# Logits first in the sort stage, an early list of expert blocks, and a down product with tokens as rows

## The chip, the cores and the metric
One core of one Trainium2 chip runs the whole program. The metric is device time in microseconds, the median of the runs of one kernel. Five engines work from queues of their own, in order: PE (TensorE, matmuls; PEld are its weight loads), DVE (VectorE), ACT (ScalarE), POOL (GpSimd) and SP (SyncE, which only issues DMAs here). They wait for each other by semaphores. TensorE's clock is granted at one of two levels, 1.2 and 2.4 GHz; 1.00 in the profile is the higher.

## The reference
Two decoder layers over x of 128 sequences, 64 tokens, 128 features (8192 tokens in all), float32:

```
x = x + xattn0(layernorm(x), ctx)      # 16 heads of 8, relative bias
x = x + moe0(layernorm(x))             # 15 experts, 3 of them a token, and 2 shared blocks
x = x + xattn1(layernorm(x), ctx)
x = x + moe1(layernorm(x))             # 16 experts, 2 of them a token, and a shared one
```

The first expert layer is what the change is about. With `F = 128`:

```
scores = softmax(xt @ gate_w.T); topk_w, topk_idx = top_k(scores, 3)
topk_w = topk_w / (sum(topk_w) + 1e-20)
h = xt @ fc1_w[e].T + fc1_b[e];  xh, g = h[:F], h[F:]
y_e = (gelu(g) * xh * mult[e]) @ fc2_w[e].T + fc2_b[e]
out = sum over the 3 experts of topk_w * y_e, + the shared block with its own bias
```

## The kernel before
The program is a row of stages, and each engine's queue is written out by hand.

1. Attention 0 (to about 390 us).
2. The sort stage, `expert_sort`, 16 groups (`FG`) of 512 tokens (`FT` = 4 tiles of 128). A group g makes the router's logits, the softmax, the top three and each token's place in its expert's list in DRAM (`sorted`); GpSimd then writes the group's normalised rows there with 12 indirect DMAs (L2155). In the same group stands the shared expert (two blocks b: `gate`, `up`, `multiply`, then `down`, `copy_y`, `back_y`, `add_residual`), and the keys and values of attention 1 for two chunks of 256 tokens (`second_keys`: `turn`, `copy`, `values`, `place`; `project`, `high`, `low`, `stack0`, `stage0`, `stack1`, `stage1`; `now` = 2g, `was` = 2g - 1). Within it, `route_scores`, `route_top`, `route_marks` turn logits into marks (DVE), `rank` counts them (PE, L1850), `place_rows` makes the addresses (DVE, to L2071), `statistics` and `normalise` are the layer norm of group g + 2. ScalarE loads a table before the exponential of the softmax (L1941) and again before gelu (L1937).
3. The page stage, `expert_pages`. A page is 512 rows of `sorted` that belong to one expert; there are 62 (`PAGES`). `page_table` (DVE, from `mem.base`) makes the list of pages, one transpose (L2278) turns it, a copy (L2379) puts it into `rows`, from which SP and GpSimd read the address of each load. Page n: SP loads x (L2213), GpSimd the expert's weights (L2416, row of gate, up and down, 128 columns each, and 4 columns of biases and mult) and multiplies down's weights by mult (L2420); PE transposes x (L2244), `gate` (L2252), `up` (L2258), `down` (L2266); ScalarE copies the transposed x (L2301), makes gelu (L2307) and copies y with its bias as a column (L2314); PE transposes y back (L2274); DVE multiplies (L2336) and copies y (L2343), and SP stores it to `paged` (L2218). PE's order for page n is x transposes of n + 2, gate of n + 1, y transposes of n - 1, up of n + 1, down of n. At n = 58 SP's queue holds the first loads of attention 1 (`beside`), ahead of the store of page 57.
4. Attention 1 begins with gathers from `paged` (L926, about 921 us), then the second expert layer.

The order that the diff rearranges, for TensorE in the sort stage:

```
            gate(g, 0)
            if g:
                keys["tensor"](pe, "project", was)
            up(g, 0)
            gate(g, 1)
            keys["tensor"](pe, "turn", now)
...
            up(g, 1)
            if more:
                logits(g + 1)
            keys["tensor"](pe, "values", now)
```

## Time and profile before

| | us |
|---|---|
| median of 3 runs | 1788.97 (1783.59 to 1789.99) |
| profiled execution | 1780.69 |
| its span, first to last instruction | 1779.0 |
| TensorE busy | 1568.3 (88%) |
| VectorE busy | 1280.8 (72%) |
| ScalarE busy | 1058.3 (59%) |
| GpSimd busy | 945.8 (53%) |
| mean granted TensorE clock | 0.955 |

The busy shares are means over stages that differ. A time in a row below is the microsecond from the span's start; "x4" counts instructions that the view merged; what stands in square brackets behind a row is the engine's idle time before it and what ended it.

### The profile page before, as it was taken

The numbers are of one execution on the slowest core, as the hardware profiler recorded it, in microseconds if no ns is written. First come the engines' busy times: TensorE is split into PE (matmuls) and PEld (weight loads), VectorE is DVE, ScalarE is ACT, GpSimd is POOL, SyncE is SP. The second block draws the span as 40 slices with busy tenths as digits, with TensorE's granted clock in tenths as the row PEclk, the third lists the DMA queues.
The fourth block names the chain that finished last, engine by engine and source line by source line (L and its number), as shares of the span: only waits on it lengthen the run. The fifth ranks groups of instructions, "written<-read, shape, count | busy, mean of one in ns | idle before, by whom it ended". The sixth has DMA issues, their size and how long they took to land. (4 is left out here: it accounts for less than half of the span.)

```text
span 1779.0 us, 42898 instructions
## 1 busy us (share of the span) xinstructions
PE 1568.3 (88%) x13077; PEld 1223.5 (69%) x13077; DVE 1280.8 (72%) x3581; ACT 1058.3 (59%) x1937; POOL 945.8 (53%) x1075
## 2 busy tenths in 40 slices
PE   7999999977777885999945888888789999999998
PEld 6888888865555553555524777777667777777776
DVE  3999999987666652554425898988767878787775
ACT  3777777754545553555524777777656565656564
POOL 4444444427767762333337777777135555555554
PEclk9999999989988997999976999999889999999999
DMA  2433333545656555777753676667510101010100
GB/s 79 101 97 94 94 94 98 125 147 197 209 202 211 204 200 176 212 212 207 213 141 98 183 196 197 184 193 197 160 46 19 37 18 36 18 35 18 35 12 25
DMA packets 187059, 223.31 MB, mean 126 GB/s; under 512 B 22432, under 2 KB 138784, under 8 KB 186816
## 3 DMA queue, kind: packets, MB, share of 16 engines
q1 hardware_dynamic: 170688, 184.39, 34.6%
q0 software_dynamic: 16256, 37.51, 8.0%
q8 instruction: 56, 0.92, 0.2%
q14 instruction: 59, 0.48, 0.1%
HBM read 117.75 MB, written 87.29 MB: 115 GB/s over the span
## 5 line engine op out<-in xcount | busy, mean ns | idle before, releaser
L1597 POOL TENSOR_TENSOR ff_hl<-probs,ff_hh 128x512 fp32r<-128x512 f32 x128 | 166.5, 1301 | 197.9 <-ACT ff_hh L1301 197.9
L2155 POOL DMA_INDIRECT sorted<-s_xn,s_posu x192 | 185.8, 968 | 85.8 <-issue 53.1
L926 POOL DMA_INDIRECT parts<-paged,slot_now x192 | 186.3, 970 | 72.9 <-issue 53.3
L623 ACT ACTIVATE probs<-probs 128x1024 f32<-128x1024 f32 x128 | 137.3, 1073 | 107.4 <-DVE probs L784 100.2
L463 PE MATMUL bank<-qk,wd 128*128 128x256 f32 x768 | 144.3, 311 | 40.6 <-DVE qk L746 29.8
L489 PE MATMUL bank<-kst,qst 128*128 128x256 f32 x1024 | 164.6, 304 | 5.9 <-DVE probs L784 4.7
L1295 ACT ACTIVATE probs<-bank 128x512 f32<-128x512 f32 x176 | 105.2, 598 | 89.3 <-PE bank L1167 85.9
L502 PE MATMUL bank<-ident,probs 128*128 128x128 f32 x1024 | 138.2, 279 | 14.5 <-ACT probs L623 13.5
L489 PEld LDWEIGHTS bank<-kst,qst 128*128 128x128 f32 x1024 | 140.2, 195 | 15.1 <-issue 6.8
L463 PEld LDWEIGHTS bank<-qk,wd 128*128 128x128 f32 x768 | 106.6, 195 | 63.6 <-issue 36.9
L630 ACT COPY probsT<-bank 128x512 f32<-128x512 f32 x256 | 138.8, 598 | 10.6 <-PE bank L502 5.8
L894 POOL TENSOR_TENSOR probs<-probs,rowmax 128x512 f32<-128x512 f32 x64 | 69.9, 1093 | 117.8 <-DVE rowmax L776 117.8
L502 PEld LDWEIGHTS bank<-ident,probs 128*128 128x128 f32 x1024 | 115.9, 143 | 23.9 <-issue 13.8
L2416 POOL DMA_DIRECT2D p_w<-in_wpage x62 | 35.9, 579 | 151.0 <-issue 151.0
L1301 ACT CAST ff_hh<-probs 128x512 fp32r<-128x512 f32 x128 | 79.1, 618 | 60.7 <-DVE probs L1502 34.4
L2343 DVE COPY p_y<-bank 128x512 f32<-128x512 f32 x62 | 42.9, 692 | 99.9 <-PE bank L2274 91.3
L2314 ACT ACTIVATE probsT<-bank,p_w 128x512 f32<-128x512 f32 x62 | 42.6, 688 | 96.2 <-PE bank L2266 96.2
L1495 DVE TENSOR_TENSOR probsT<-bank,probs 128x512 f32<-128x512 f32 x88 | 60.4, 687 | 52.2 <-PE bank L1167 25.6
L1687 PE MATMUL bank<-qk,wd 128*128 128x256 f32 x256 | 51.4, 328 | 50.9 <-DVE qk L1715 48.0
L1710 ACT CAST kstage<-bank 128x512 fp32r<-128x512 f32 x64 | 37.5, 586 | 96.8 <-PE bank L1687 83.7
L1495 DVE TENSOR_TENSOR xcT<-bank,probs 128x512 f32<-128x512 f32 x88 | 60.5, 687 | 46.8 <-PE bank L1167 28.2
L518 PE MATMUL bank<-probsT,vst 128*32 128x64 f32 x4096 | 89.1, 225 | 5.6 <-ACT probsT L630 3.9
(277 smaller groups left out, 4503.0 us busy)
## 6 DMA issues: line engine op xcount, KB each, us to landing
kst<-kstage SPq DMA_DIRECT2D x128, 128.0 KB
vals<-vst SPq DMA_DIRECT2D x32, 512.0 KB, 3.9
keys<-kstage SPq DMA_DIRECT2D x32, 512.0 KB, 3.5
kst<-keys SPq DMA_DIRECT2D x128, 128.0 KB
vst<-vals SPq DMA_DIRECT2D x32, 512.0 KB
p_x<-sorted SPq DMA_DIRECT2D x62, 256.0 KB, 2.7
paged<-p_y SPq DMA_DIRECT2D x62, 256.0 KB, 3.6
p_w<-in_wpage POOLq DMA_DIRECT2D x62, 194.0 KB, 3.7
```

The lines of the kernel that those rows point to most:

```text
L463: last = nc.tensor.matmul(out, mem.stack[:, i, part, 2 * (n % 2) + jj, :], mem.qk[:, part, i * AN:(i + 1) * AN], start=(part == 0), stop=( ...
L489: last = nc.tensor.matmul(scores[:, j * 256:(j + 1) * 256], mem.qst[:, g.u, j * AT + t, b, :], mem.kst[:, g.u, :, j, t * P + b * S:t * P + ...
L502: last = nc.tensor.transpose(pT_ps[:, hp * P:(hp + 1) * P], mem.probs[:, t, hp * P:(hp + 1) * P], mem.ident[:])
L518: last = nc.tensor.matmul(o_ps[32 * (hp % 4):32 * (hp % 4) + 32, col + b * S:col + (b + 1) * S], mem.vst[:, g.u, (2 * t + b) * HP + hp, :] ...
L623: nc.scalar.activation(mem.probs[:, t, :], mem.probs[:, t, :], ACT.Exp).then_inc(exp_done, 1)
L630: nc.scalar.copy(mem.probsT[:, half, :], pT_ps[:, half * 512:(half + 1) * 512]).then_inc(pT_ready, 1)
L926: nc.gpsimd.indirect_dma_start(out=mem.parts[:, h.u, t, k, :], out_offset=None, in_=dram["paged"], in_offset=bass.IndirectOffsetOnAxis(ap= ...
L1295: nc.scalar.activation(activated[:, n], gate_ps[n], act_fn).then_inc(act_done, 1)
L1301: nc.scalar.copy(hh[b % LAG], hid[:, n]).then_inc(h_hi, 1)
L1495: nc.vector.tensor_tensor(product[n], up_ps[n], activated[:, n], ALU.mult)\
L1597: nc.gpsimd.tensor_tensor(hl[b % LAG], hid[:, n], hh[b % LAG].bitcast(F32), ALU.subtract).then_inc(h_lo, 1)
L2155: nc.gpsimd.indirect_dma_start(out=dram["sorted"], in_=xn[:, g % RING, t, :], in_offset=None, out_offset=bass.IndirectOffsetOnAxis(ap=posu ...
```

## The change
It has three parts, and some moves that go with them.

- Page stage: `down` uses the hidden tile as the stationary operand in four blocks of 128 tokens, so that y comes out with tokens as rows; `back_y` and ScalarE's `copy_y` are gone; VectorE's `copy_y` adds the bias, which now stands in every partition's row of `wpage` (`WROW` from 388 to 515 columns). The weights' loads go from GpSimd's queue to SP's. The transposed x has two PSUM banks, y three buffers, and x uses the sort stage's buffers.
- List of pages: the three constants are loaded at the end of attention 0, the table is made by VectorE in group 14 and read out in group 15. SP starts the page stage with three weight loads.
- Sort stage: a new order in the queues of all four engines; `logits(g + 1)` and the exponential come first in a group, x is transposed two groups ahead, `rank` and the chunks move. The three one-hot operations and the three products with the ranks are each one operation. `second_keys` counts on attention's semaphores (the same waits with other numbers).

The orders of the sort stage's loops (TensorE, ScalarE, VectorE), and SP's:

```diff
@@ expert_sort sync
             keys["sync"](sp, "load", 2 * g + 3)
+            keys["sync"](sp, "store_keys", 2 * g)
+            keys["sync"](sp, "store_values", 2 * g + 1)
             store(g)
             if g + RING < FG:
                 load(g + RING)
-            keys["sync"](sp, "store_values", 2 * g + 1)
-            keys["sync"](sp, "store_keys", 2 * g)
@@ expert_sort tensor
         logits(0)
+        transpose_x(1)
+        rank(0)
         for g in range(FG):
             more = g + 1 < FG
-            if g == 0:
-                rank(0)
             now, was = 2 * g, 2 * g - 1
             if more:
-                transpose_x(g + 1)
+                logits(g + 1)
             gate(g, 0)
             if g:
-                keys["tensor"](pe, "project", was)
+                keys["tensor"](pe, "stack0", was)
             up(g, 0)
+            keys["tensor"](pe, "turn", now)
             gate(g, 1)
-            keys["tensor"](pe, "turn", now)
-            if g:
-                keys["tensor"](pe, "stack0", was)
-            up(g, 1)
-            if more:
-                logits(g + 1)
-            keys["tensor"](pe, "values", now)
             if g:
                 keys["tensor"](pe, "stack1", was)
-            down(g)
+            keys["tensor"](pe, "values", now)
+            if more:
+                rank(g + 1)
+            if g == FG - 1:
+                listing["tensor"](pe)
+            up(g, 1)
             keys["tensor"](pe, "project", now)
             keys["tensor"](pe, "turn", now + 1)
+            down(g)
             keys["tensor"](pe, "stack0", now)
-            if more:
-                rank(g + 1)
             keys["tensor"](pe, "values", now + 1)
+            keys["tensor"](pe, "stack1", now)
+            if g + 2 < FG:
+                transpose_x(g + 2)
             back_y(g)
-            keys["tensor"](pe, "stack1", now)
-        keys["tensor"](pe, "project", AG - 1)
+            keys["tensor"](pe, "project", now + 1)
@@ expert_sort scalar
         exponentials(0)
+        copy_xT(1)
         for g in range(FG):
             more = g + 1 < FG
+            now, was = 2 * g, 2 * g - 1
+            if g:
+                keys["scalar"](act, "high", was)
             if more:
-                copy_xT(g + 1)
-            now, was = 2 * g, 2 * g - 1
+                exponentials(g + 1)
             activate(g, 0)
             if g:
-                keys["scalar"](act, "high", was)
+                keys["scalar"](act, "stage0", was)
+            keys["scalar"](act, "copy", now)
             activate(g, 1)
-            keys["scalar"](act, "copy", now)
-            if g:
-                keys["scalar"](act, "stage0", was)
-            if more:
-                exponentials(g + 1)
             if g:
                 keys["scalar"](act, "stage1", was)
-            copy_y(g)
             keys["scalar"](act, "high", now)
             keys["scalar"](act, "copy", now + 1)
+            copy_y(g)
             keys["scalar"](act, "stage0", now)
             keys["scalar"](act, "stage1", now)
+            if g + 2 < FG:
+                copy_xT(g + 2)
@@ expert_sort vector
-            multiply(g, 0)
-            if g + 2 < FG:
-                statistics(g + 2)
             if g:
                 keys["vector"](dve, "low", was)
-            multiply(g, 1)
             if more:
                 route_scores(g + 1)
-            keys["vector"](dve, "place", now)
+            multiply(g, 0)
             if more:
                 route_top(g + 1)
                 route_marks(g + 1)
+            if g + 2 < FG:
+                statistics(g + 2)
+            keys["vector"](dve, "place", now)
+            if g == FG - 1:
+                listing["rows"](dve)
+            if more:
+                place_rows(g + 1)
+            if g == FG - 2:
+                listing["vector"](dve)
+            multiply(g, 1)
             keys["vector"](dve, "low", now)
+            keys["vector"](dve, "place", now + 1)
             if g + 2 < FG:
                 normalise(g + 2)
-            if more:
-                place_rows(g + 1)
             add_residual(g)
-            keys["vector"](dve, "place", now + 1)
```

The merged operations and the page stage:

```diff
-            for k in range(KTOP):
-                nc.vector.tensor_tensor(onehot[:, :, k, :], mem.iota[:].unsqueeze(1).to_broadcast([P, FT, NE]),
-                                        rows(which[:, :, k:k + 1], NE), ALU.is_equal)
+            nc.vector.tensor_tensor(onehot[:].rearrange("p t k e -> p (t k) e"), ...)
@@ expert_pages sync
+        def load_weights(n):
+            if n >= RING:
+                sp.wait_ge(y_ready, ONE + n - RING + 1)
+                sp.wait_ge(hidden, TWO + n - RING + 1)
+            row = sp.value_load(rows[0:1, n:n + 1], min_val=0, max_val=(EXPERTS[0] - 1) * P)
+            sp.dma_start(w[:, n % RING], dram["wpage"][bass.ds(row, P), :]).then_inc(w_loaded[n % RING], 16)
...
+        sp.wait_ge(chain, LISTED)
+        for n in range(RING - 1):
+            load_weights(n)
...
             if n:
                 store(n - 1)
+            if n + RING - 1 < PAGES:
+                load_weights(n + RING - 1)
@@ expert_pages tensor
-                pe.wait_ge(yT_ready, ONE + n - 1)
-            nc.tensor.matmul(y_ps[n % 2][:, :], w[:, n % RING, 2 * P:3 * P], hid[:, n % 2], start=True, stop=True)\
-                .then_inc(down_done, 1)
+                pe.wait_ge(y_ready, ONE + n - 1)
             for t in range(FT):
+                last = nc.tensor.matmul(y_ps[n % 2][:, t * P:(t + 1) * P], hid[:, n % 2, t * P:(t + 1) * P],
+                                        w[:, n % RING, 2 * P:3 * P], start=True, stop=True)
+            last.then_inc(down_done, 1)
...
-            if n:
-                back_y(n - 1)
@@ expert_pages vector
         def copy_y(n):
-            dve.wait_ge(y_back, ONE + n + 1)
+            dve.wait_ge(down_done, ONE + n + 1)
...
+            bias = w[:, n % RING, WBIAS + 3:WROW].unsqueeze(1).to_broadcast([P, FT, D])
+            nc.vector.tensor_tensor(y[:, n % YRING], y_ps[n % 2][:, :].rearrange("p (t d) -> p t d", t=FT), bias, ALU.add)\
+                .then_inc(y_ready, 1)
```

## Rows read from the trace of the kernel before

**Rows 1.** Busy us (and instructions) per engine, clock, DMA share, GB/s, by stretch.
```profile
462.00:479.00 17.00, 13.29 (x78) 9.12 (x78) 10.24 (x52) 6.84 (x13) 10.79 (x12) 0.80 0.58 205
...
780.00:840.00 60.00, 60.00 (x246) 33.37 (x246) 29.68 (x55) 32.64 (x54) 20.33 (x34) 1.00 0.72 212
```

**Rows 2.** Timeline of TensorE over one page: start us, us, instruction.
```profile
762.22 0.60 PE L2244 MATMUL bank<-ident,p_x 128*128 128x128 f32 x4
...
763.51 0.60 PE L2274 MATMUL bank<-ident,probsT 128*128 128x128 f32 x4
763.95 1.02 PE L2258 MATMUL bank<-xcT,p_w 128*128 128x512 f32 x2
...
765.67 0.60 PE L2244 MATMUL bank<-ident,p_x 128*128 128x128 f32 x4
```

**Rows 3.** Timeline of TensorE: x transposes of the sort stage's groups, first and last.
```profile
392.34 1.11 PE L1832 MATMUL bank<-ident,s_xn 128*128 128x128 f32 x4
...
643.22 0.60 PE L1832 MATMUL bank<-ident,s_xn 128*128 128x128 f32 x4
```

**Rows 4.** Page, costliest groups: GpSimd's scatters, busy us, mean ns, idle before.
```profile
L2155 POOL DMA_INDIRECT sorted<-s_xn,s_posu x192 | 185.8, 968 | 85.8 <-issue 53.1
```

**Rows 5.** Timeline of one group of the sort stage, VectorE and ScalarE.
```profile
532.60 0.22 DVE L2059 TENSOR_TENSOR s_ranks<-bank,base 128x64 f32<-128x64 f32 x1 [0.32 <-PE bank L1852]
...
533.94 0.69 DVE L2085 TENSOR_TENSOR s_xnew<-bank,s_x 128x512 f32<-128x512 f32 x1
...
536.66 0.69 ACT L1937 ACTIVATE probs<-bank,s_bsh 128x512 f32<-128x512 f32 x1
...
538.78 0.87 DVE L1989 BATCH_NORM_STATS2 s_st<-s_x 128x6 f32<-128x128 f32 x4 [0.59 <-DMA s_x<-x]
...
540.18 0.48 DVE L1715 SCALAR_TENSOR_TENSOR qk<-bank,bqk,qk 128x256 fp32r<-128x256 f32 x1
...
542.28 1.28 ACT L1941 ACT_TABLE_LOAD   x1
542.41 0.75 DVE L2078 SCALAR_TENSOR_TENSOR probs<-bank,s_bsh,probs 128x512 f32<-128x512 f32 x1 [1.75 <-PE bank L1865]
...
543.83 0.86 DVE L1728 TENSOR_TENSOR vst<-bank,bv 64x256 f32<-64x256 f32 x2
...
544.72 0.41 DVE L2024 MAX8 s_top<-s_pexp 128x8 f32<-128x16 f32 x4
...
547.96 0.48 DVE L1715 SCALAR_TENSOR_TENSOR qk<-bank,bqk,qk 128x256 fp32r<-128x256 f32 x1
...
548.36 1.11 DVE L2005 TENSOR_SCALAR s_xn<-s_x,s_mv,s_rstd 128x128 f32<-128x128 f32 x4
```

**Rows 6.** Timeline of TensorE: one group's logits, 8 weight loads, 8 short matmuls.
```profile
542.21 0.96 PE L1841 MATMUL bank<-s_gateT,o_sb 128*128 128x15 f32 x8
```

**Rows 7.** SP's x loads: first four, one later, and issue to landing of all.
```profile
688.62 3.63 SPq L2213 DMA_DIRECT2D p_x<-sorted  x4
...
763.67 0.33 SPq L2213 DMA_DIRECT2D p_x<-sorted  x1
...
DMA to landing us min/median/max: 2.5/2.7/4.8
```

**Rows 8.** Timeline of the end of the page stage, SP, VectorE, GpSimd.
```profile
896.46 0.43 SPq L367 DMA_DIRECT2D wq<-in_wq  x1
...
904.33 14.80 SPq L2218 DMA_DIRECT2D paged<-p_y  x5
...
912.53 0.69 DVE L2343 COPY p_y<-bank 128x512 f32<-128x512 f32 x1 [8.58 <-DMA paged<-p_y]
...
921.64 1.07 POOL L926 DMA_INDIRECT parts<-paged,slot_now  x1 [15.63 <-DMA paged<-p_y]
```

**Rows 9.** Timeline between sort stage and page stage, SP and TensorE.
```profile
679.78 0.43 SPq L2220 DMA_DIRECT2D p_thr<-in_thr  x1
...
691.47 0.87 PE L2244 MATMUL bank<-ident,p_x 128*128 128x128 f32 x3 [4.25 <-DMA p_x<-sorted]
```

More of the change, by code:

```diff
@@ L45 @@
 WBIAS = 3 * P
-WROW = WBIAS + 4
+WROW = WBIAS + 3 + D
 def add(k, n):
@@ L2062, in place_rows @@
             dve.wait_ge(place, PLACE * h + 1)
-            for k in range(KTOP):
-                last = nc.vector.tensor_tensor(spots[:, :, k, :], onehot[:, :, k, :], ranks[:], ALU.mult)
-            last.then_inc(place, 1)
+            nc.vector.tensor_tensor(spots[:], onehot[:], ranks[:].unsqueeze(2).to_broadcast([P, FT, KTOP, NE]), ALU.mult)\
+                .then_inc(place, 1)
             dve.wait_ge(place, PLACE * h + 2)
@@ L2162, in expert_sort @@
             "sorted": [(scattered[i], 16 * FT * KTOP * ((FG - i + RING - 1) // RING)) for i in range(RING)],
-            "padded": (padded, 16 * ne), "placed": (place, PLACE * FG), "keys": keys_done, "shared": shared}
+            "tables": (tables, 16 * 5), "padded": (padded, 16 * ne), "placed": (place, PLACE * FG), "keys": keys_done, "shared": shared,
+            "rows": [xn[:, i] for i in range(RING)] + [x[:, 0]]}
     return dict(sync=sync, tensor=tensor, scalar=scalar, vector=vector, gpsimd=gpsimd), done
@@ L2206, in expert_pages, with load_constants, turn_table, list_rows @@
     CHAIN, LISTED = 11, 12
+    def load_constants(sp):
+        sp.dma_start(thr[:], dram["thr"]).then_inc(tables, 16)
+        sp.dma_start(below[:].rearrange("p e f -> p (e f)"), dram["below"]).then_inc(tables, 16)
+        sp.dma_start(pidx[:], dram["pidx"]).then_inc(tables, 16)
+    def turn_table(pe):
+        pe.wait_ge(chain, CHAIN)
+        nc.tensor.transpose(mem.banks[2][0:32, 0:P], page[:], mem.ident[:]).then_inc(turned, 1)
+    def list_rows(dve):
+        dve.wait_ge(turned, 1)
+        nc.vector.tensor_copy(rows[:], mem.banks[2][0:32, 0:P]).then_inc(chain, 1)
     def sync(sp, beside):
@@ L2225, in sync @@
             sp.wait_ge(s, v)
-        sp.wait_ge(chain, LISTED)
         for n in range(RING + 2):
@@ L2410, in gpsimd @@
     def gpsimd(pool, beside):
-        def load(n):
-            if n >= RING:
-                pool.wait_ge(yT_ready, ONE + n - RING + 1)
-                pool.wait_ge(hidden, TWO + n - RING + 1)
-            row = pool.value_load(rows[0:1, n:n + 1], min_val=0, max_val=(EXPERTS[0] - 1) * P)
-            pool.dma_start(w[:, n % RING], dram["wpage"][bass.ds(row, P), :]).then_inc(w_loaded[n % RING], 16)
         def scale(n):
@@ L2421, in scale @@
                                     w[:, n % RING, WBIAS + 2:WBIAS + 3], None, ALU.mult).then_inc(w_scaled, 1)
-        pool.wait_ge(chain, LISTED)
-        for n in range(RING - 1):
-            load(n)
         for n in range(PAGES):
             scale(n)
-            if n + RING - 1 < PAGES:
-                load(n + RING - 1)
-    done = {"paged": [(stored[i], 16 * (PAGES // 2)) for i in range(2)], "slots": (compact, 4 * FG)}
-    return dict(sync=sync, tensor=tensor, scalar=scalar, vector=vector, gpsimd=gpsimd), done
+    done = {"paged": [(stored[i], 16 * ((PAGES - i + YRING - 1) // YRING)) for i in range(YRING)], "slots": (compact, 4 * FG)}
+    page_list = dict(sync=load_constants, tensor=turn_table, vector=page_table, rows=list_rows)
+    return dict(sync=sync, tensor=tensor, scalar=scalar, vector=vector, gpsimd=gpsimd), done, page_list
 def decoder_kernel(nc, dram, out):
@@ L2470, in decoder_kernel @@
         keys, keys_done = second_keys(nc, shared, mem, dram)
-        f0, x2_ready = expert_sort(nc, ctx, held, mem, dram, x1, x2, x1_ready["group"], keys, keys_done)
-        p0, paged = expert_pages(nc, ctx, held, mem, dram, x2_ready)
+        listing = {}
+        f0, x2_ready = expert_sort(nc, ctx, held, mem, dram, x1, x2, x1_ready["group"], keys, keys_done, listing)
+        p0, paged, page_list = expert_pages(nc, ctx, held, mem, dram, x2_ready)
+        listing.update(page_list)
         held.close()
@@ L2586, in layout @@
     n = EXPERTS[0]
-    columns = np.stack([bias_gate[:n], bias_up[:n], mult[:n], a["L0_ffn_fc2_b"]], 2)
-    t["wpage"] = np.concatenate([blocks[:n].reshape(n, P, 3 * P), columns], 2).reshape(n * P, WROW)
+    columns = np.stack([bias_gate[:n], bias_up[:n], mult[:n]], 2)
+    down_bias = np.tile(a["L0_ffn_fc2_b"][:, None, :], (1, P, 1))
+    t["wpage"] = np.concatenate([blocks[:n].reshape(n, P, 3 * P), columns, down_bias], 2).reshape(n * P, WROW)
     t["wsh"] = blocks[n:].transpose(1, 0, 2, 3).reshape(P, -1)
```

171 lines of the change are left out of this document (77 added, 94 removed).

## Prediction
> **What bounds the kernel now.** I read the page of the profile first: TensorE is the busiest engine over the whole span, so the two stages that the diff touches have to be read apart. The table of stages comes next [rows 1]. In the page stage (62 expert blocks, "pages", 691 to 919 us) TensorE is busy all the time at the full clock and the DMA engines are busy 0.72 of it. In the sort stage (392 to 680 us) it is busy 13.3 of 17 us, at a mean clock of 0.80 in that slice, so something else paces it.
>
> The TensorE timeline shows one page as a closed cycle: x transposes at 762.22, next page's x transposes at 765.67, so 3.45 us a page. In it 763.51 to 763.95 are the four transposes of y, 0.44 us, and from 763.95 two matmul groups fill the 1.72 us to 765.67, 0.86 us each [rows 2]. Four groups make it: x transposes 0.43, gate, up and down 0.86 each, y transposes 0.43. Nothing waits. Page stage: bound by TensorE's instruction stream.
>
> The sort stage repeats a group of 512 tokens. The x transposes of consecutive groups (15 in all; the first and the last stand there) start at 392.34 and 643.22, 14 groups apart: 17.92 us a group [rows 3]. GpSimd's floor is lower: 12 scatters of 0.97 us with some 0.3 us before each are 15.2 us, and one small operation stands between them; taken as long as a scatter (an estimate) that is 16.45 us [rows 4]. So the group is paced by a chain through TensorE, ScalarE and VectorE. Walked with the durations of the timeline [rows 5] in the old queue order, it is: transposes 0.6, ScalarE's copy 0.6, table load 1.3, gelu 0.7, multiply 0.8, statistics 1.4 and low part 0.5 on VectorE (to 6.0), stack0 0.6 and up 1.1 (7.7), logits 0.9, values 0.6 (9.1), place 0.9, the routing operations 3.2, low part 0.5 (13.7), then on TensorE stack0, rank, values, y transposes, stack1, 2.7: 16.4 us. The measured 17.9 is 1.5 more, for waits on DMAs and stretches at half clock.
>
> **The change, part by part.**
>
> *Down product with tokens as rows.* Removed per page: one down product (two passes of 512 columns, 0.86 us), four y transposes (0.44), ScalarE's copy with bias and VectorE's copy. Added: four products of 128 columns, each in two passes, so 8 weight loads and 8 short matmuls, and one VectorE addition. The nearest row for 8 weight loads with short matmuls is the logits burst: 8 in 0.96 us with its drain, some 0.11 each [rows 6], so 0.86 to 0.90 us. The addition reads PSUM and SBUF over 128x512, as the residual addition does in 0.69 us [rows 5]; VectorE then has 0.75 + 0.69 and at most 0.7 of slot compaction in 3 us. ScalarE has 1.3 us a page left. TensorE's cycle becomes 0.43 + 3 x 0.86 = 3.01; I take 3.05 for the 0.11 spacing. Ends: 3.01, and 3.45 if another resource takes over. The second PSUM bank for x only takes away a wait that costs nothing in the steady cycle.
>
> *Weights move from GpSimd's queue to SP's, and grow* from 194 to 258 KB a page (the bias as 128 columns in every row). SP then issues per page an x load, a y store and a weight load. An x load costs SP 1.10 us (four in 3.63 [rows 7]), since it reads the block's row first; a weight load has the same form; the store 0.4. That is 2.6 us, under 3.05, so SP is no bound, with 0.4 spare. In time: x load leaves 1.45 us after the x transposes start (763.67 against 762.22 [rows 2, 7]) and ends 0.33 later, the store follows at 1.9 (y is ready at 1.1), the weight load leaves at 3.1. Its page's gate starts two cycles and 0.4 later, so the landing may take 2 x 3.05 + 0.3 - 3.1 = 3.3 us. The 256 KB x loads on that queue land in 2.5 to 4.8 us, median 2.7 [rows 7]. So the weights are just in time. If landing takes L, the cycle is the larger of 3.05 and (3.1 + L - 0.3) / 2. DMA traffic per page is 788 KB in 3.05 us, 258 GB/s; scaled from 0.72 at 212 GB/s [rows 1] the engines are busy 0.88.
> The Trainium skill (DMA: Bandwidth & Descriptors, section Queues, rings and completion order) says that each DMA engine takes turns between the queues that have work, a packet at a time. By that rule weights on a queue of their own shared with x and y, while on SP's they stand behind the y store. An estimate from the rule, one store's 0.8 us more, gives L = 3.5 and a cycle of 3.15, 6 us more over the stage. No row here shows weights on SP's queue.
>
> For 57 pages (up to the point where SP issues the next stage's loads): 57 x (3.45 - 3.05) = -23 us. The last four pages lose something. SP spends 7.9 us on those loads (896.46 to 904.33), and the store behind them landed only at 912.53 [rows 8]. Now page 61's weights stand behind them too: they leave SP 9 us after 896.46's counterpart, land 8.2 later (17.3), then gate, up and two down products at half clock 6.9, copy 0.9, landing 2.8: 27.9. Before, the gathers began at 921.64, 25.2 after. +2.7 us.
>
> *Early list.* Before, the three constant loads start at 679.78 when the keys are stored, the table is made behind them, and the first x transposes run at 691.47: 11.7 us [rows 9]. Now the list is there, but SP issues three weight loads first: 0.8 + 3 x 1.1, then landing 2.8, is 6.9. -4.8 us. The table itself, 3.5 us of VectorE, moves into the second last group, on its chain, where statistics and normalise (2.5 us) have no work any more, so 0.8 us is left there with the last group's shorter chain counted. Three more DMA issues ahead of the sort's first loads (0.5 us each) hide behind attention; +1.5 without that cover.
>
> *Group order.* Merging three one-hot and three rank products saves some 0.15 us each on VectorE. The order decides more. Walked the same way, from the end of `project` [rows 5]: high part 0.7, exp table 1.3, exp 0.25, gelu table 1.3, gelu 0.7 (4.2); both table loads now stand one behind the other in front of gelu, and multiply(g,0) stands in VectorE's queue ahead of all routing. Then VectorE alone: multiply 0.8, routing 3.05, statistics 1.4, place 0.9, ranks 1.25, multiply 0.8 (12.4). TensorE: second half of down, stack0, values 2.2 (14.6). VectorE: place 0.9, normalise 1.1 (16.6). TensorE: x transposes, y transposes, project 1.4: 18.0 us. Against 16.4 in the old order this is longer. The new order stores keys and values earlier, so the DMA waits should go; of the 1.5 us overhead I take half: 18.7 us a group, ends 18.0 and 19.5. 14 x (18.7 - 17.92) = +10.9 us, ends +1 and +22.
> Clock: TensorE was granted 0.80 in the slice from 462 us, where it also waited, and 1.00 in the page stage, where it never does [rows 1]. In the new chain it has little to do for the 6 us of routing just ahead of down. The Trainium skill (TensorE: Matmul & The Clock Gate, section What's actually happening) says that throttled is the default state and that activity releases the throttle, which speaks against such an order. If that decides in every group, the rival below is its price; at the full clock throughout the sum would be 10 us lower.
>
> **Sum.** +10.9 + 0.8 - 4.8 - 23 + 2.7 = -13.4 us. The profiled execution took 1780.69 us (span 1779.0), below the median of the runs, 1788.97. 1767.3 of 1780.7 is 0.9925; on the median 1775.5 us.
>
> **Rivals.**
> *The group is not longer* (0.22). My walk puts the merged order at 18.0 from single durations. If the engines overlap better, the group sinks towards GpSimd's 16.45 [rows 4]: 14 x -1.47 = -21, total -45, so 1744; at 17.2 a group, -34. For it: VectorE's routing no longer waits for `place`. Against: VectorE's 8 us in one piece between gelu and down.
> *Half clock in every group: slower* (0.13). 3.7 us of TensorE's work lie on the new chain; at 1.2 GHz they take twice that, so with 0.7 us of other overhead up to 22 us, and with half of it 20.5: 14 x 2.6 = +36, total +12, 1801 us. It decides from 20.3 us a group. For it: the slice at 0.80 [rows 1]. Against: the first half of down still runs in the gap.
> *Weights land late* (0.15). With L = 4.0 the cycle is 3.4, 57 x 0.35 = +20 us, and the total is +7, near no change, 1796 us; from L = 4.3 the page stage gains nothing. For it: DMA engines at 0.88, slowest x landing 4.8 [rows 7]. Against: the median 2.7.
>
> **How the numbers follow.** Likeliest (0.50): longer groups, shorter pages, -13.4, between -25 (18.0 a group, 3.01 a page) and +3 (19.5, 3.15): 1764 to 1792. About 0.5%, 9 us, is what a measurement tells from no change. Two thirds of the likeliest, the first rival and a little of the third are faster: 0.57. The rest of the likeliest and most of the third are same: 0.27. The second and the end of the third are slower: 0.16. The range, 1750 to 1799, takes in the first rival down to 17.2 a group and cuts the second's far end.
>
> **What would show it.** x transposes of the sort stage 18.7 us apart, gelu following two table loads, VectorE's multiply(g,0) idle for gelu (wrong if under 17.9). First page transposes about 7 us later than before. 3.05 us a page with TensorE busy; no wait of gate for weights; weights landing under 3.3 us. The gathers some 13 us earlier. The prediction fails if groups fall below 17.5 or rise above 20, or if the gate waits for weights on most pages.

## Result and the profile after

The changed kernel takes 1771.0 us in the median (1768.6 to 1772.2, 4 runs) beside 1788.5 for the kernel before (1783.6 to 1790.0, 4 runs). The estimated ratio is 0.992, with a 95% interval of 0.9892 to 0.9947: faster by 0.8%, which is small but clear of the noise (the two medians alone give 0.990, the two traces 0.995). The median is inside the forecast range and 4.5 us under the forecast. The profiled execution has a span of 1769.7 us against 1779.0, so the traces can account for 9.3 us. That the sum came out nearly right is luck: two of its terms, sort stage and page stage, were wrong by 11 to 13 us each, in opposite directions.

The two traces are held together at marks that both have. T is the start of a set of x transposes: sixteen in the sort stage, sixty-two in the page stage, both counted from T0. (The first of the sixteen starts at 383.1 us in the kernel before; the prediction counted fifteen, from the second, at 392.34.)

| stretch | before, us | after, us | difference | forecast |
|---|---|---|---|---|
| sort stage, up to its last T | 643.22 | 642.78 | -0.4 | +10.9 |
| last T to the last store of keys | 36.2 | 37.0 | +0.8 | +0.8 |
| last store of keys to page stage T0 | 12.1 | 7.8 | -4.3 | -4.8 |
| T0 to T2 | 5.4 | 5.6 | +0.2 | 0 |
| T2 to T61, 59 periods | 203.5 (3.45 each) | 193.9 (3.29 each) | -9.6 | -23 |
| T61 to the first gather | 21.3 | 22.3 | +1.0 | +2.7 |
| first gather to the end | 857.3 | 860.3 | +3.0 | 0 |

The last row is no effect of the change that could be pinned down: the same code behind the gathers took 856 to 864 us in the profiles of the twelve experiments.

The table of stretches, in the columns of [rows 1], shows both stages. First the kernel before over eleven groups of the sort stage, since one slice of 17 us was a thin sample:

```profile
420.00:620.00 200.00, 157.99 (x983) 110.40 (x981) 130.84 (x627) 100.56 (x168) 143.03 (x148) 0.91 0.60 207
```

The changed kernel over the same stretch, and over the two of [rows 1]:

```profile
420.00:620.00 200.00, 150.74 (x990) 96.11 (x989) 126.85 (x589) 100.61 (x167) 141.38 (x145) 1.00 0.61 206
...
462.00:479.00 17.00, 12.70 (x73) 8.10 (x73) 11.23 (x52) 8.22 (x15) 11.97 (x13) 1.00 0.63 213
780.00:840.00 60.00, 56.03 (x287) 37.54 (x286) 29.29 (x52) 22.32 (x36) 11.22 (x18) 1.00 0.80 236
```

The granted clock of the sort stage rose from 0.91 to 1.00, though TensorE is busy for less of the time. In the page stage TensorE, busy 60.00 of 60 us before, is now busy 56.03.

**A group of the sort stage.** TensorE's timeline of the changed kernel, two sets of x transposes one group apart (they answer to [rows 3]):

```profile
517.62 0.66 PE L1834 MATMUL bank<-ident,s_xn 128*128 128x128 f32 x4 [1.22 <-DVE s_xn L2008]
...
535.48 0.66 PE L1834 MATMUL bank<-ident,s_xn 128*128 128x128 f32 x4 [1.21 <-DVE s_xn L2008]
```

17.86 us, and nearly every one of the thirteen intervals from T2 to T15 is 17.85; before they varied between 16.5 and 19.8 us. Over these thirteen the mean fell from 18.08 to 17.87 us, 2.8 us in all; the two intervals ahead of them take 2.4 us longer than before, which leaves the -0.4 of the table. The chain that was walked in the prediction is there, on ScalarE and VectorE of that group (these answer to [rows 5]):

```profile
519.68 1.28 ACT L1943 ACT_TABLE_LOAD   x1
520.97 0.26 ACT L1943 ACTIVATE s_pexp<-s_z 128x60 f32<-128x60 f32 x1
521.25 1.28 ACT L1939 ACT_TABLE_LOAD   x1
522.54 0.69 ACT L1939 ACTIVATE probs<-bank,s_bsh 128x512 f32<-128x512 f32 x1
```

```profile
523.32 0.75 DVE L2081 SCALAR_TENSOR_TENSOR probs<-bank,s_bsh,probs 128x512 f32<-128x512 f32 x1 [2.76 <-ACT probs L1939]
523.99 0.39 DVE L2027 MAX8 s_top<-s_pexp 128x8 f32<-128x16 f32 x4
...
526.84 0.86 DVE L1992 BATCH_NORM_STATS2 s_st<-s_x 128x6 f32<-128x128 f32 x4
...
530.35 0.75 DVE L2081 SCALAR_TENSOR_TENSOR probs<-bank,s_bsh,probs 128x512 f32<-128x512 f32 x1
```

The two table loads follow each other with only the exponential between them, VectorE's first multiply sits idle 2.76 us for gelu, and from 523.32 to 531.1 VectorE runs without a gap. There is no wait on a DMA in the group, and no stretch at half clock.

**A page.** TensorE and SP of the changed kernel, one cycle (they answer to [rows 2]):

```profile
742.92 0.60 PE L2275 MATMUL bank<-ident,s_xn 128*128 128x128 f32 x4
743.25 0.30 PEld L2283 LDWEIGHTS bank<-xcT,p_w 128*128 128x128 f32 x2
743.36 1.02 PE L2283 MATMUL bank<-xcT,p_w 128*128 128x512 f32 x2
744.22 1.02 PE L2289 MATMUL bank<-xcT,p_w 128*128 128x512 f32 x2
...
745.08 1.05 PE L2298 MATMUL bank<-p_w,probs 128*128 128x128 f32 x8
...
745.88 0.33 SPq L2244 DMA_DIRECT2D p_w<-in_wpage  x1
745.97 0.60 PE L2275 MATMUL bank<-ident,s_xn 128*128 128x128 f32 x4
```

The cycle is 3.05 us, with down in 0.89, and the DMA of the weights leaves 2.96 us after T: close to what was worked out. The PE array begins to load gate's weights 0.33 us after T, and a DMA serves the gate two cycles later, so the time it may take is 6.10 + 0.33 - 2.96, about 3.5 us; the prediction had reckoned 3.3. But not every page is like that. Waits for the weights between 720 and 860 us (total us, times, longest), and the time from issue to landing of the 42 weight loads there:

```profile
PEld bank L2283 <- DMA p_w<-in_wpage: 11.3, 15, 1.5
PE bank L2283 <- DMA p_w<-in_wpage: 7.9, 13, 1.3
...
DMA to landing us min/median/max: 2.6/3.6/4.8
```

Gate waits on about one page in three, and the mean period is 3.29 us. Of the 59 intervals from T2 to T61, 32 are 3.05 us and the longest is 4.59.

**Handover and tail.** SP and TensorE of the changed kernel at the start of the page stage ([rows 7, 9] before), and TensorE and GpSimd at its end ([rows 8] before):

```profile
679.81 0.33 SPq L1656 DMA_DIRECT2D keys<-kstage  x1
681.20 2.58 SPq L2244 DMA_DIRECT2D p_w<-in_wpage  x3
684.68 2.51 SPq L2236 DMA_DIRECT2D s_xn<-sorted  x3
...
892.38 0.34 SPq L2244 DMA_DIRECT2D p_w<-in_wpage  x1
...
899.32 2.08 PE L2283 MATMUL bank<-o_sb,p_w 128*128 128x512 f32 x2 [8.97 <-DMA p_w<-in_wpage]
...
909.44 1.05 POOL L927 DMA_INDIRECT parts<-paged,slot_now  x1 [9.21 <-DMA paged<-p_y]
```

The weights of page 61 leave at 892.38, behind attention 1's loads, and gate waits 8.97 us for them.

### The profile page after: what moved, and what is told of

Read it like the earlier page. It is cut to its first block and busy times, and to the rows that moved or that the text cites. A ratio compares the mean times of both kernels' runs of the same rounds, so it can differ in the third digit from the quotient of the medians.

```text
span 1769.7 us, 42926 instructions
## 1 busy us (share of the span) xinstructions
PE 1538.5 (87%) x13201; PEld 1217.0 (69%) x13201; DVE 1271.2 (72%) x3517; ACT 1019.4 (58%) x1873; POOL 910.3 (51%) x1013
## 5 line engine op out<-in xcount | busy, mean ns | idle before, releaser
L464 PE MATMUL bank<-qk,wd 128*128 128x256 f32 x768 | 144.0, 311 | 44.7 <-DVE qk L747 34.3
L2422 POOL TENSOR_SCALAR p_w<-p_w 128x128 f32<-128x128 f32 x62 | 38.2, 616 | 187.1 <-DMA p_w<-in_wpage 187.1
L2380 DVE SCALAR_TENSOR_TENSOR probs<-bank,p_w,probs 128x512 f32<-128x512 f32 x62 | 46.5, 750 | 122.0 <-PE bank L2289 122.0
L503 PEld LDWEIGHTS bank<-ident,probs 128*128 128x128 f32 x1024 | 114.6, 142 | 22.3 <-issue 13.1
L1496 DVE TENSOR_TENSOR xcT<-bank,probs 128x512 f32<-128x512 f32 x88 | 60.4, 687 | 46.4 <-PE bank L1168 27.6
L669 ACT CAST qst<-bank 128x256 fp32r<-128x256 f32 x256 | 83.4, 386 | 7.7 <-PE bank L464 7.7
L519 PEld LDWEIGHTS bank<-probsT,vst 128*32 128x32 f32 x4096 | 68.8, 110 | 27.0 <-issue 10.1
L2298 PEld LDWEIGHTS bank<-p_w,probs 128*128 128x128 f32 x496 | 66.1, 195 | 29.7 <-issue 29.7
```

Source lines behind the costliest of these rows:

```text
L464: last = nc.tensor.matmul(out, mem.stack[:, i, part, 2 * (n % 2) + jj, :], mem.qk[:, part, i * AN:(i + 1) * AN], start=(part == 0), stop=( ...
L503: last = nc.tensor.transpose(pT_ps[:, hp * P:(hp + 1) * P], mem.probs[:, t, hp * P:(hp + 1) * P], mem.ident[:])
L519: last = nc.tensor.matmul(o_ps[32 * (hp % 4):32 * (hp % 4) + 32, col + b * S:col + (b + 1) * S], mem.vst[:, g.u, (2 * t + b) * HP + hp, :] ...
L669: last = nc.scalar.copy(mem.qst[:, h.u, 2 * AT * n:2 * AT * (n + 1), b, b * S:(b + 1) * S], src[:, :, b, :])
L1496: nc.vector.tensor_tensor(product[n], up_ps[n], activated[:, n], ALU.mult)\
```

## Experiments

Three questions: why pages take 3.29 and not 3.05 us, why a group takes 17.85 and not 18.7, and what the order is worth without the merged operations. All kernels start from the changed one. "Period" is the mean from T2 to T61 of the page stage, "group" that from T2 to T15 of the sort stage, "clock" that of 420 to 620 us, each from the one profiled execution. The kernels were timed in several batches, in which the kernel before had medians of 1780.3 to 1788.5 us, so rows are compared by their ratios rather than by their medians.

| kernel | median (range), us | ratio to before, 95% | group | clock | period | T61 to gather |
|---|---|---|---|---|---|---|
| before | 1788.5 (1783.6-1790.0) | 1 | 18.08 | 0.91 | 3.45 | 21.3 |
| changed | 1771.0 (1768.6-1772.2) | 0.992 (0.9892-0.9947) | 17.87 | 1.00 | 3.29 | 22.3 |
| weights on GpSimd's queue | 1767.0 (1764.0-1772.5) | 0.9911 (0.9884-0.9939) | 17.9 | 1.00 | 3.34 | 14.9 |
| five weight buffers | 1750.5 (1747.1-1752.8) | 0.9814 (0.9789-0.9839) | 17.9 | 1.00 | 3.05 | 15.0 |
| old sort order | 1766.8 (1762.9-1777.8) | 0.9916 (0.9888-0.9944) | 17.40 | 0.96 | 3.28 | 21.8 |
| statistics late | 1749.7 (1745.7-1756.8) | 0.9815 (0.9788-0.9843) | 16.45 | 1.00 | 3.24 | 21.2 |
| five buffers, statistics late | 1730.1 (1727.4-1736.8) | 0.9709 (0.9685-0.9732) | 16.46 | 1.00 | 3.05 | 15.5 |
| separate marks | 1784.2 (1777.9-1790.4) | 0.9999 (0.9982-1.0017) | 18.51 | 0.96 | 3.28 | 21.9 |
| no bias bytes | 1767.5 (1765.5-1769.6) | 0.9905 (0.9884-0.9927) | 17.9 | 1.00 | 3.24 | 20.7 |
| weights before attention | 1766.5 (1766.1-1770.1) | 0.9909 (0.9887-0.993) | 17.9 | 1.00 | 3.33 | 17.6 |
| five buffers, GpSimd's queue | 1748.9 (1748.1-1749.6) | 0.9806 (0.9788-0.9825) | 17.9 | 1.00 | 3.06 | 15.3 |
| five buffers, old order | 1742.8 (1740.3-1744.7) | 0.9774 (0.9755-0.9793) | 17.39 | 0.94 | 3.05 | 14.1 |
| both, separate marks | 1734.3 (1733.3-1740.5) | 0.9735 (0.9711-0.9759) | 16.87 | 0.99 | 3.05 | 16.2 |
| both, first weights early | 1732.3 (1727.9-1735.5) | 0.972 (0.9696-0.9743) | 16.45 | 1.00 | 3.05 | 15.6 |

Differences of 3 to 5 us between two rows of this table lie within the intervals of their ratios; for those the traces speak, not the totals.

### The weights' loads

Back on GpSimd's queue:

```diff
-            if n + RING - 1 < PAGES:
-                load_weights(n + RING - 1)        # SP
@@ gpsimd
             scale(n)
+            if n + RING - 1 < PAGES:
+                load_weights(n + RING - 1)
```

> The changed kernel with one edit: the weights' loads of the page stage go back to GpSimd's queue, with the same buffers and the same waits. The changed kernel's pages come every 3.29 us on average (696.36 to 887.14 for 58 periods), 3.05 at best, and gate waits for a weight load on one page in three or four. Theory (the load is late because on SP's queue it stands behind the y store and the next x load): the landing gets shorter, the waits of gate for weights go, 3.05 to 3.10 us a page, 11 to 14 us faster than the changed kernel, about 1757 to 1760 us. Rival (the load is late because of when it may leave and how many bytes it brings, whatever the queue): landing and waits as before, 3.25 to 3.35 us a page, within 3 us of the changed kernel. Third: GpSimd issues a load behind its multiplication of down's weights, so that the load leaves later still: 3.4 us a page or more, 6 us slower.

The period was 3.34 us and gate still waited, for 11.1 us in 11 waits between 720 and 860 us. The landing took longer, not less:

```profile
DMA to landing us min/median/max: 3.7/4.4/6.2
```

So the first theory falls: taking the weights out from behind x and y did not bring them sooner. The edit also changed the moment at which a load leaves, and the landing on GpSimd's queue was slow before the change too (3.7 us in the median for 194 KB), so whether the place behind x and y costs anything on SP's queue is not separated. That the total is no worse comes from the tail: page 61's weights no longer stand behind attention 1's loads, 14.9 us instead of 22.3.

Five buffers for the weights, same queue, same bytes:

```diff
-    w = sb("w", [P, RING, WROW])
+    w = sb("w", [P, WRING, WROW])          # WRING = 5
-            if n + RING - 1 < PAGES:
-                load_weights(n + RING - 1)
+            if n + WRING - 1 < PAGES:
+                load_weights(n + WRING - 1)
```

> The changed kernel with five buffers for the page stage's weights in place of four, so that each load may leave one page earlier than it is needed now; queue and bytes are the same. Theory (lateness of the landing alone stands between 3.29 and 3.05 us a page): no wait of gate for weights is left, 3.05 to 3.08 us a page, 12 to 14 us faster than the changed kernel. Rival (the DMA engines, busy 0.80 to 0.84 there, or the x loads are what limits): the waits move to the x transposes or to the stores, 3.2 us a page or more, at most 5 us faster. It also puts four weight loads instead of three ahead of the first page: about 1.1 us later start in both cases.

Its table of stretches and its landings between 720 and 860 us:

```profile
720.00:860.00 140.00, 140.00 (x737) 96.16 (x736) 77.27 (x144) 58.44 (x93) 28.57 (x47) 1.00 0.87 262
```

```profile
DMA to landing us min/median/max: 3.2/3.9/5.2
```

TensorE is busy 140.00 of 140 us, with the DMA engines at 0.87, more than in the changed kernel (0.80). The landing is slower, 3.9 us, and harms nothing, since each load leaves one period earlier. All 59 intervals from T2 to T61 are 3.05 us. The theory holds: lateness of the landing, and nothing else, stood between 3.29 and 3.05. The gain in the total is 19 us by the ratios. In the traces 14 us are pages and 7 us are tail (page 61's load now leaves ahead of attention 1's). With one more load ahead of it the first page starts 1.3 us later behind the last store of keys, but the next two intervals take 1.4 us less.

With fewer bytes, the down bias left out:

```diff
-            sp.dma_start(w[:, n % RING], dram["wpage"][bass.ds(row, P), :])
+            sp.dma_start(w[:, n % RING, 0:WBIAS + 3], dram["wpage"][bass.ds(row, P), 0:WBIAS + 3])
```

> The changed kernel in which the weights' load of a page brings 387 of the 515 columns of each row: the down bias is left out and its columns are zero (VectorE still adds them), so that a load is 194 KB as before the change. Four buffers, SP's queue. Theory (the time from a weight load's issue to its landing, 3.6 us in the median, is mostly bytes behind one another on busy DMA engines): landing 3.0 us or less, few waits, 3.05 to 3.12 us a page, 8 to 12 us faster than the changed kernel. Rival (it is a fixed cost and the place behind the x load and the y store): landing 3.4 to 3.6, 3.2 to 3.3 us a page, under 4 us.

```profile
DMA to landing us min/median/max: 2.8/3.4/5.3
```

A quarter fewer bytes took 0.2 us off the median landing and 0.05 off the period. This is the rival: the bytes are a small part. What the rest of the 3.6 us is made of stays open; neither the queue nor the bytes account for it.

Five buffers and GpSimd's queue together:

> Five weight buffers as in the run with five buffers, but the weights' loads on GpSimd's queue. With four buffers that queue gave 3.34 us a page, because GpSimd sends a load only behind its multiplication of the weights that are just landing; with five buffers on SP's queue it was 3.05 and no wait. Theory (only the time ahead of need counts, not the queue): 3.05 us a page, no or few waits of gate for weights, total within 4 us of the five buffers on SP's queue (1750.5). Rival (GpSimd's queue stays late, since each load is tied to the landing before it): 3.15 us a page or more, 1756 us or more.

Median landing 4.4 us as on that queue before, period 3.06, no wait of gate for weights. What counts is how long ahead of its use a load leaves, on either queue.

The last weight load ahead of attention 1's loads in SP's queue:

```diff
-            if n == PAGES - RING:
-                beside("sync", sp)
             if n:
                 store(n - 1)
             if n + RING - 1 < PAGES:
                 load_weights(n + RING - 1)
+            if n == PAGES - RING:
+                beside("sync", sp)
```

> The changed kernel with one move in SP's queue at page 58: store and the last weight load stand ahead of attention 1's loads instead of behind them. Theory (gate of page 61 waits 9 us for that load alone, which leaves at 892.38): that wait goes, the first gather comes 6 to 8 us earlier, 5 to 8 us in the total. Rival (the stores behind attention's loads are what the gathers wait for, whatever page 61 does): the first gather at most 2 us earlier. A third possibility, attention 1 given its loads later, would show as a later start of its first matmuls behind the gathers.

The wait of 9 us is gone and the first gather follows T61 by 17.6 us, 4.7 less than in the changed kernel; the lower end of what was expected is not reached. The total doesn't settle it: 4.5 us in the medians, 2 us by the ratios, both within their uncertainty, and the pages of this trace took 2.7 us longer.

### The order of the sort stage

The old orders of the four queues back, all else as changed:

> The changed kernel with the queues of the sort stage in the order of the kernel before (TensorE, ScalarE, VectorE, SP), but with the merged one-hot and rank products, the early list and the new page stage. Theory A (the new order's chain is as long as the old one with its waits, 17.85 against 17.92 us a group): the sort stage takes 17.7 to 17.95 us a group and the total is within 4 us of the changed kernel. Theory B (the merged operations alone would have made the old order shorter, so that the new order costs time): 17.4 to 17.6 us a group, 4 to 7 us faster than the changed kernel. Theory C (the new order is what keeps the clock up, and the old order loses more beside the early list): above 18.1 us a group, 4 us slower or more. In all of them the granted clock of the sort stage falls back from 1.00 to about 0.9 if the order is what raised it.

17.40 us a group against 17.87, and the last T comes 9 us sooner than in the changed kernel (250.9 us from T0 against 259.8). That is theory B: the new order costs time. The total alone did not show it (0.9916 against 0.992), but with five buffers on both sides it does:

> The sort stage in its old order (17.27 us a group, at a clock of 0.96) together with five weight buffers. If the two stages are independent (theory), five buffers give here what they gave behind the new order, 20 us: 1766.8 - 20 = 1747 us, 17.1 to 17.5 us a group, 3.05 us a page. Rival (the old order leaves the clock low, or its merged operations profit in one run only): 17.7 us a group or more and 1753 us or more.

1742.8 us against 1750.5 (7 us by the ratios), with no overlap of the runs, nor with the five buffers on GpSimd's queue, which were timed beside it (1748.1 to 1749.6); 13 groups at 0.48 us less are 6.2 us. It was 4 us faster than the sum of the two parts.

What the half clock takes from the old order can be read in TensorE's timeline. The kernel before, the same wait in two groups, two groups apart, and what followed it:

```profile
486.06 0.71 PE L1687 MATMUL bank<-qk,wd 128*128 128x256 f32 x4 [2.00 <-DVE qk L1715]
486.60 1.02 PE L1865 MATMUL bank<-o_sb,s_wsh 128*128 128x512 f32 x2
...
521.10 0.71 PE L1687 MATMUL bank<-qk,wd 128*128 128x256 f32 x4 [1.92 <-DVE qk L1715]
521.64 1.53 PE L1865 MATMUL bank<-o_sb,s_wsh 128*128 128x512 f32 x2
```

And the old order with merged operations:

```profile
552.73 1.20 PE L1688 MATMUL bank<-qk,wd 128*128 128x256 f32 x4 [2.99 <-DVE qk L1716]
553.73 1.91 PE L1867 MATMUL bank<-o_sb,s_wsh 128*128 128x512 f32 x2
```

Two matmuls of 512 columns that take 1.02 us at the full clock took 1.53 (at 521.64) and 1.91 (at 553.73), right behind idle times of 1.92 and 2.99 us. But behind 2.00 us at 486.06 they took 1.02: the clock had not fallen. From 420 to 620 us the kernel before has eight stretches at half clock, each behind an idle time of 1.65 to 1.94 us, and other idle times of that length, and the two longest (2.00 and 1.99 us), with none behind them. So the length of one idle time does not tell which is followed by half clock. In the changed kernel the longest idle times of TensorE in a group are 1.1 to 1.3 us, and no such stretch appears.

Merged operations taken apart again, in the new order (the products with the ranks; the one-hot operations likewise):

```diff
-            nc.vector.tensor_tensor(spots[:], onehot[:], ranks[:].unsqueeze(2).to_broadcast([P, FT, KTOP, NE]), ALU.mult)\
-                .then_inc(place, 1)
+            for k in range(KTOP):
+                last = nc.vector.tensor_tensor(spots[:, :, k, :], onehot[:, :, k, :], ranks[:], ALU.mult)
+            last.then_inc(place, 1)
```

> The changed kernel with the three one-hot operations and the three products with the ranks separate again, as before. From the traces: one-hot takes 0.48 us to the next operation with three and 0.28 with one, the products 0.53 against 0.39. Theory (VectorE's run from max to place_rows lies whole on the group's chain): 17.85 + 0.33 = 18.2 us a group, 14 groups give +4.6 us. Rival (part of it is slack): 17.85 to 18.0 us, under 2 us.

Neither theory nor rival held: 13 us, and the whole gain of the change gone (ratio 0.9999). Half of the groups take 18.2 us as the theory says, but the others take 18.4 to 18.6 and one 20.6. Of that last one, the opening idle time and what came behind it:

```profile
557.63 0.66 PE L1834 MATMUL bank<-ident,s_xn 128*128 128x128 f32 x4 [1.45 <-DVE s_xn L2008]
558.12 0.81 PE L1882 MATMUL bank<-ident,probsT 128*128 128x128 f32 x4
558.72 1.06 PE L1678 MATMUL bank<-oT,wk 128*128 128x256 f32 x2
...
561.14 2.05 PE L1862 MATMUL bank<-o_sb,s_wsh 128*128 128x512 f32 x2
```

From 558.12 to 565.4 the matmuls run at half clock (the granted clock is 0.53 from 558 to 565 us). So 0.35 us more of VectorE in the chain in each of thirteen groups is 4.6 us directly, and 3.6 more come on top up to the last T (268.0 us from T0 against 259.8). 2.4 of them are this one group and its half clock; the rest is spread over groups of 18.4 to 18.6 us, and not all of these hold a stretch at half clock, so its cause is open. That the new order keeps the full clock only by a small margin is read from this run. The remaining 5 us of the 13 lie behind that stage, in stretches that vary from profile to profile.

With this run all four combinations of order and operations are there, in us a group: old order 18.08 separate and 17.40 merged, new order 18.51 separate and 17.87 merged. In the sort stage the merged operations bring 0.6 to 0.7 us a group under either order, and the new order costs 0.4 to 0.5 under either. The order did raise the clock, from 0.91 to 0.96 and from 0.96 to 1.00, but that did not pay for the longer chain.

Statistics of group g + 2 behind the second multiply:

```diff
-            if g + 2 < FG:
-                statistics(g + 2)
             keys["vector"](dve, "place", now)
...
             multiply(g, 1)
             keys["vector"](dve, "low", now)
+            if g + 2 < FG:
+                statistics(g + 2)
             keys["vector"](dve, "place", now + 1)
```

> The changed kernel with one edit in VectorE's queue of the sort stage: the layer norm statistics of group g + 2 (1.4 us) move from before place of the first chunk to behind the second multiply and the low part, where VectorE waits for TensorE. Theory (the group of 17.85 us is one chain that leads through VectorE's run of routing, statistics, place and place_rows): 16.5 to 16.9 us a group, as then GpSimd's scatters are the bound; 14 groups give 13 to 18 us. Rival (the group is bound elsewhere, by GpSimd's scatters and their single operation, or by the chain over both table loads on ScalarE): 17.7 us a group or more, within 3 us of the changed kernel.

Every group is 16.45 us. GpSimd's timeline of this kernel:

```profile
521.84 0.96 POOL L2162 DMA_INDIRECT sorted<-s_xn,s_posu  x1 [0.31 <-issue]
523.07 1.04 POOL L2146 TENSOR_TENSOR s_rstd<-s_veps,minus_half 128x4 f32<-128x4 f32 x1 [0.27 <-DVE s_veps L1999]
524.31 1.03 POOL L2162 DMA_INDIRECT sorted<-s_xn,s_posu  x1 [0.20 <-issue]
```

Twelve scatters 1.26 us apart and the one operation between them, back to back: GpSimd is the bound. 1.4 us off VectorE's run made each group 1.4 us shorter, down to that bound, which shows that this part of the run was on the chain whole.

The two edits that gained, together:

> The changed kernel with both earlier edits: five weight buffers and statistics behind the second multiply. Either alone gave 1750 us. If they lie in different stages and add (theory): sort groups 16.45 us apart, pages 3.05 us apart with no wait for weights, 1770.5 - 19 - 20 = about 1731 us, 0.971 of the kernel before. If the second gives back what the first brought (rival: a later stage has a bound of its own that absorbs it, as 3 us were lost behind 909 us in the changed kernel): 1738 to 1745 us.

1730.1 us, the fastest kernel here: 3% below the kernel before, and the two gains add. With the marks separate again:

> Both edits (five buffers, statistics late) with the one-hot and rank operations separate again. With the statistics in the chain these 0.33 us cost 13 us, as the clock also fell behind longer idle times of TensorE. Theory (a group is the longer of GpSimd's 16.45 us and a chain that is about as long without the statistics): 16.45 to 16.8 us a group, at most 5 us more than the 1730 us. Rival (any lengthening of VectorE's run tips the clock): groups above 17 us in part, clock of the stage under 0.98, 8 us more or above.

Twelve of thirteen groups take 16.76 us and one 18.17; 4 us in the total. The chain without the statistics is about as long as GpSimd's part, and from 420 to 620 us the clock falls in one group instead of in several. That fall stands behind an idle time of 1.30 us, and the other groups have the same idle time without one.

Last, the first weight loads ahead of the last store of keys:

> Both edits (five buffers, statistics late; 1730 us) and the first four weight loads moved ahead of the sort stage's last keys store in SP's queue, since the list of pages is there at 649 us and SP has nothing to do between 656 and 659. Theory (the four loads, 3.7 us at 660.57, stand wholly in front of the first x loads): x loads 4 us earlier, first page transposes at about 664 instead of 668.46, total 1726 us. Rival (the first x loads wait for the scatters or for the DMA engines, not for SP): less than 1.5 us earlier.

SP in this kernel:

```profile
657.48 0.83 SPq L1793 DMA_DIRECT2D x<-s_xnew  x1
660.02 4.29 SPq L2228 DMA_DIRECT2D p_w<-in_wpage  x4
664.35 0.43 SPq L1656 DMA_DIRECT2D keys<-kstage  x1
665.69 3.10 SPq L2243 DMA_DIRECT2D s_xn<-sorted  x3
```

SP reached the first of these loads only 1.7 us after the store ahead of it, they took 4.3 us, and the keys' store and the x loads stood behind them. Counted from the last T of the sort stage the pages start 1.0 us earlier (45.5 against 46.4 us) and the total is the same. The rival's number held (less than 1.5 us), but not its reason: the x loads did stand behind SP's work, because the weight loads filled more than the gap that they were meant for.

## Why the prediction was right and where it was wrong

**The sign and the size of the sum** were right by luck: the two largest of its five terms were wrong, and they cancelled.

**Down product, right.** Eight short matmuls in 0.89 us (0.86 to 0.90 forecast), the addition 0.68, SP's order and instants within 0.2 us of what was worked out, a cycle of 3.05 where weights are there in time. Nothing but the late weights stood in its way: with five buffers the DMA engines stood at 0.87 and TensorE at 140 of 140 us.

**"So the weights are just in time": the step that failed in the page stage.** The budget of 3.3 us was slightly short, as it was 3.5. What failed is the landing. It was taken from the median x load, 2.7 us [rows 7]; it was 3.6, and ranged from 2.6 to 4.8. The profile of the kernel before lists the weight loads themselves, smaller and on GpSimd's queue, with KB and median us to landing:

```profile
p_w<-in_wpage POOLq DMA_DIRECT2D x62, 194.0 KB, 3.7
```

That is the nearer row, and by it the weights would have been expected late. By the formula of the prediction 3.6 gives 3.2 us a page; by the measured budget it is 3.1, and the rest is the spread: a late page is not made up by an early one, so the mean was 3.29, -9.6 us instead of -23. Gate did not wait on most pages, but on one in three. The rival with late weights (0.15) had the mechanism, but at an L of 4.0, so that 3.4 us a page was too high a price. (By its own formula the page stage gains nothing from an L of 4.1, not 4.3.) The estimate drawn from the Trainium skill (DMA: Bandwidth & Descriptors, section Queues, rings and completion order) was 3.5 for the landing and 3.15 a page, close to the measured 3.6 us; but the weights on a queue of their own landed in 4.4 us, so sharing the queue is not shown as the reason.

The x loads' landing also grew, from 2.7 to 3.4 us in the median, with the DMA share up from 0.72 to 0.80: a landing time read in the kernel before was used for a kernel that moves more per microsecond.

**"Of the 1.5 us overhead I take half": the step that failed in the sort stage.** The walk at full clock gave 18.0 us for the new order, measured 17.85. The overhead of 0.7 was not there. The overhead of the old order had been put down to DMA waits and half clock; the new order has neither. The price of the order was right in sign: against the old order with the same merged operations it costs 0.5 us a group (17.40 to 17.87). By the prediction's own sign this step was wrong, as the groups came under 17.9 us. The merged operations were put at 0.15 us for each of the two sets of three; 0.35 us of VectorE is what they take off directly, but they brought 0.6 to 0.7 us a group. What hid the price of the order is that the old order never ran at its own walk: it was 16.4 walked and 18.08 measured, with the clock at 0.91, and 17.40 once VectorE's merged operations had shortened it.

**Half clock in every group (0.13): not so in this kernel.** The clock was 1.00 from 420 to 620 us. What was said for it, one slice at 0.80 in the kernel before, holds one half-clock stretch behind an idle time of 1.94 us, and the new order has no idle time above 1.3 us in a group; that this is what kept the clock up is not shown. The Trainium skill's statement (TensorE: Matmul & The Clock Gate, section What's actually happening), that throttled is the default state and activity releases the throttle, was read against the new order because of VectorE's long run. In the changed kernel the trace does not bear that out (1.00 with 151 of 200 us busy, against 0.91 with 158 before); with the marks taken apart, 0.35 us more of that run, the clock did fall.

**The group is not longer (0.22)**: true as its name says, 17.87 us against 18.08, but not as it was priced (17.2 us or less). It named better overlap towards GpSimd's 16.45; that came only when the statistics left the chain, and then to the hundredth.

**Early list** -4.3 us (forecast -4.8): the x loads left 4.9 us behind the store of keys instead of 4.1. **The table** in the chain: +0.8, as forecast. The first page transposes were forecast 7 us later than before and came 3.9 earlier, which is the sort stage's term. **Tail** +1.0 (forecast +2.7): the mechanism as described, with a gate wait of 9 us, its size too large by 1.7.

## What to carry to other kernels

When an instruction stream gets shorter, check the look-ahead of its loads in periods, not in time: here a load that needed 3.6 us in the median, at times 4.8, and had 3.5 cost more than half of what the new product could bring, and one more buffer brought all of it back. Take the landing time from the rows of that same load. Price a new order against the old one at its own walked length, and do not carry the measured excess of the old one (waits, half clock) over to the new without a reason; then move from the chain whatever has a later consumer, as the statistics here, until the next engine's back-to-back work is the bound.

## What was not expected of the hardware

- Weight loads of 258 KB landed 3.6 us after issue from SP's queue and 4.4 us from GpSimd's (medians, at 239 and 233 GB/s); with 194 KB it was 3.4 from SP's queue and, in the kernel before, 3.7 from GpSimd's.
- TensorE's clock held at 1.00 from 420 to 620 us with idle times of up to 1.3 us in each group. With 0.35 us more per group it fell in some groups, behind idle times of 1.27 to 1.46 us, and held behind others of 1.45 us. In the kernel before it fell behind 1.65 to 1.94 us and held behind 2.00 us. The kernel before had TensorE busier than the changed one (158 of 200 us against 151). What decides was not tried by itself.
- TensorE stayed busy 140 of 140 us with the DMA engines at 0.87 and 262 GB/s.
